# A four-layer network on eight cores: order of weight products, slab transfers and staging, and x laid in PSUM for the mixing

## The edit

Four things are changed. (1) Layer 0's mixing: TensorE lays each pair of slabs of x into its own PSUM bank by a product with the identity (`keep_x`), three of them ahead of the wait for the attention weights and the fourth behind the projection product; the four mixing products accumulate on top, ScalarE copies the sums to SBUF, and VectorE only takes statistics. (2) In layer 1, all of the third layer's weight products are formed and rounded earlier: product 2 ahead of slab 1's staging and product 3 in round 0; the combining steps follow in rounds 1 and 2. (3) In round `o` of 1 and later, VectorE stages slab `o+2` behind `scale_shift`, at the round's end; slab 2 is staged in round 0 as before. (4) SP issues slab `o`'s centre before the side rows of slab `o-1`.

```diff
--- before.py
+++ after.py
@@ -156,7 +156,7 @@
         ps_qkv, ps_f, ps_o, ps_out = bank[0:2], bank[2:6], bank[6], bank[7]
         ps_mean, ps_var = bank[7][:, 0:1], bank[7][:, 1:2]
         ps_att, ps_gram, ps_v = bank[0:3] + bank[5:6], bank[3], [bank[4], bank[6]]
-        ps_mix = [bank[6], bank[5]]
+        ps_mix = [bank[5], bank[2], bank[4], bank[6]]
         ps_lead, ps_lower, ps_sum = bank[0], [None, bank[1:3], bank[5:7]], bank[3:5]
 
         def sem(name):
@@ -435,14 +435,14 @@
                             move_rows(sp, phase, 0, 0)
                             move_rows(sp, phase, 0, 2)
                         if o >= 2:
+                            sp.wait_ge(parts, phase * PAIRS + o // 2 + 1)
+                            if o >= SLOTS:
+                                sp.wait_ge(conv_done, BLOCKS * ((phase - 1) * SLABS + o - SLOTS + 1))
+                            move_centre(sp, phase, o)
                             if o > 2:
                                 sp.wait_ge(staged, phase * SLABS + o)
                                 move_rows(sp, phase, o - 1, 0)
                                 move_rows(sp, phase, o - 1, 2)
-                            sp.wait_ge(parts, phase * PAIRS + o // 2 + 1)
-                            if o >= SLOTS:
-                                sp.wait_ge(conv_done, BLOCKS * ((phase - 1) * SLABS + o - SLOTS + 1))
-                            move_centre(sp, phase, o)
                             move_rows(sp, phase, o, 1)
                         if o == SLABS - 1:
                             sp.wait_ge(staged, phase * SLABS + o + 1)
@@ -685,14 +685,20 @@
 
             pe.wait_ge(att_dve, 1)
             pe.matmul(bank[0][0:C, 0:C], ones48[0:C, :], a2[0:C, :], start=True, stop=True).then_inc(att_pe, 1)
+            def keep_x(e):
+
+                if e == PAIRS - 1:
+                    pe.wait_ge(v_chan_ready, PAIRS)
+                pe.matmul(ps_mix[e][:, :], eye, x_pair(e), start=True, stop=False)
+
+            for e in range(PAIRS - 1):
+                keep_x(e)
             pe.wait_ge(att_dve, 3)
             pe.matmul(bank[1][0:CQ, 0:HALF], flat(attn[0:C]), w_projT[0:C, :], start=True, stop=True).then_inc(att_pe, 1)
+            keep_x(PAIRS - 1)
             pe.wait_ge(mix_ready, 1)
-
             for e in range(PAIRS):
-                pe.wait_ge(v_chan_ready, e + 1)
-                wait(pe, mix_added, e - 1)
-                pe.matmul(ps_mix[e % 2][:, :], flat(mix_w[0:CQ]), v_chan[0:CQ, e, :], start=True, stop=True).then_inc(mixed, 1)
+                pe.matmul(ps_mix[e][:, :], flat(mix_w[0:CQ]), v_chan[0:CQ, e, :], start=False, stop=True).then_inc(mixed, 1)
 
             def first_conv(l):
 
@@ -981,8 +987,11 @@
             act.wait_ge(att_act, 2)
             act.wait_ge(att_sub, 1)
             act.activation(a2[0:C, :], a1[0:C, :], ACT.Exp, bias=r4[0:C, :], scale=-1.0, accum_out=r1[0:C, :]).then_inc(att_exp, 1)
-            for slab, mixes in ((1, 1), (SLABS - 2, PAIRS)):
-                act.wait_ge(mix_added, mixes)
+            for e in range(PAIRS):
+                act.wait_ge(mixed, e + 1)
+                act.copy(x_pair(e), ps_mix[e][:, :]).then_inc(mix_added, 1)
+            act.wait_ge(mix_added, PAIRS)
+            for slab in (1, SLABS - 2):
                 act.copy(*halo(slab)).then_inc(halo_done, 1)
 
             def save_qkv(l, o, k):
@@ -1030,9 +1039,9 @@
                 if l == 0:
                     round_weights(2, 0)
                     round_weights(2, 1)
+                    round_weights(2, 2)
                 for o in range(SLABS):
                     if l == 0 and o == 1:
-                        round_weights(2, 2)
                         round_weights(2, 3)
                     run(normalise, l, o - 2)
                     run(save_qkv, l, o, 0)
@@ -1300,8 +1309,6 @@
                 dve.bn_stats(x_stats[half_of(o), o // 2, :], x_slab(o)).then_inc(x_stat, 1)
 
             for e in range(PAIRS):
-                dve.wait_ge(mixed, e + 1)
-                dve.tensor_tensor(x_pair(e), ps_mix[e % 2][:, :], x_pair(e), ALU.add).then_inc(mix_added, 1)
                 dve.wait_ge(mix_added, e + 1)
                 dve.bn_stats(x_stats[:, e, :], x_pair(e)).then_inc(x_stat, 1)
 
@@ -1397,18 +1404,21 @@
                 if l == 0:
                     build_product(2, 0)
                     build_product(2, 1)
+                    build_product(2, 2)
                 stage(l + 1, 1)
                 for o in range(SLABS):
                     if o == 0:
                         if l == 0:
+                            build_product(2, 3)
                             for n in range(2):
                                 then_wait(dve.tensor_copy(w_out[0:CQ, n, 0, :], w_outT[n][0:CQ, :]))
                                 then_wait(dve.tensor_tensor(w_out[0:CQ, n, 1, :], w_outT[n][0:CQ, :], w_out[0:CQ, n, 0, :].bitcast(F32), ALU.subtract))
+                    if o == 0:
+                        stage(l + 1, 2)
                     if l == 0 and o == 1:
-                        build_product(2, 2)
-                        build_product(2, 3)
                         build_combined(2, 0)
                         build_combined(2, 1)
+                        build_combined(2, 2)
                     run(residual, l, o - 3)
                     run(multiply, l, o - 1, 0)
                     run(multiply, l, o - 1, 1)
@@ -1416,12 +1426,8 @@
                     if o in (1, 3):
                         stage_pair(l + 1, (o + 3) // 2)
                     run(new_stats, l, o - 3)
-                    if o != 1 and o + 2 < SLABS:
-                        stage(l + 1, o + 2)
-                    if o + 2 == SLABS - 1:
-                        mask_ones(l + 1, SLABS - 1, STAGED - 1)
-                    if l == 0 and o in (2, 3):
-                        build_combined(2, o)
+                    if l == 0 and o == 2:
+                        build_combined(2, 3)
                     run(stats, l, o - 1)
                     run(moments, l, o - 1)
                     run(split_yt, l, o - 2)
@@ -1430,9 +1436,12 @@
                         multiply(l, FIRST_HALF, 1)
                         add_products(l, FIRST_HALF)
                     run(scale_shift, l, o - 1)
+                    if o and o + 2 < SLABS:
+                        stage(l + 1, o + 2)
                     if o == 1:
-                        stage(l + 1, 3)
                         mask_ones(l + 1, 3, 0)
+                    if o + 2 == SLABS - 1:
+                        mask_ones(l + 1, SLABS - 1, STAGED - 1)
 
                 low_last(l)
                 residual(l, SLABS - 3)
```

## What the kernel has to compute

```python
x = x + attention(_gn(x), ...)        # 1x1 + depthwise 3x3, channel attention, 1x1 projection
x = x + fft_layer(_gn(x), L1_...)     # see below
x = x + fft_layer(_gn(x), L2_...)
x = x + scan(_gn(x), ...)             # four directional recurrences with a 5-tap conv

def fft_layer(x, ...):
    hidden = _conv2d(x, w_hidden, b_hidden)                                  # 1x1
    qkv = _conv2d(hidden, w_dw, b_dw, groups=C6, padding='SAME')             # depthwise 3x3
    q, k, v = jnp.split(qkv, 3, axis=1)
    out = irfft2(rfft2(q 8x8 patches) * rfft2(k 8x8 patches))
    normed = (out - mu) / jnp.sqrt(var + EPS) * gamma + beta                 # over channels
    return _conv2d(v * normed, w_out, b_out)                                 # 1x1
```

## The kernel as it stood

| | before |
|---|---|
| time, median of 3 | 441.24 us |
| the profiled execution: its own time / span of its slowest core | 442.19 / 440.0 us |
| spans of the 8 cores | 435.4 to 440.0 us |
| TensorE matmul busy | 373.2 us (85%) |
| VectorE busy | 288.8 us (66%) |
| ScalarE / GpSimd busy | 193.7 / 193.2 us (44% each) |
| mean granted TensorE clock of this core | 0.908 |
| TensorE waits, 66 to 270 us: for VectorE's `yt_lo` ahead of the projection | 3.0 us in 3 waits, the longest 2.2 |
| the same, for GpSimd's `z` ahead of a transposition | 1.8 us in 2 waits, the longest 1.4 |
| the same, for ScalarE's `v_ring` ahead of a convolution | 1.0 us in 1 wait |

### One profiled run, no edit

One profiled execution on the slowest core, in us unless ns is written; L12 is line 12 of the kernel. 1 busy time (PEld: TensorE's weight loads), 2 busy tenths in 40 slices (PEclk: granted clock), 3 DMA queues, 4 the chain that ended last, 5 costly groups with the idle time before them and its releaser, 6 DMA issues. The chain is left out here.

```text
span 440.0 us, 13996 instructions; the slowest of 8 cores (435.4 to 440.0 us)
## 1 busy us (share of the span) xinstructions
PE 373.2 (85%) x5074; PEld 332.1 (75%) x5074; DVE 288.8 (66%) x1298; ACT 193.7 (44%) x614; POOL 193.2 (44%) x410
## 2 busy tenths in 40 slices
PE   0589795489799998578999998589999969999996
PEld 0578692288599997378889997278988858989884
DVE  6755944788566657753566657767777746777774
ACT  1534532447466655246576555266127770111110
POOL 4121000053457676124455555245555524555773
PEclk9998996699989999569999999569999985999999
DMA  6577630151312100043223100000000000000011
GB/s 171 167 171 185 165 121 0 25 121 42 84 34 67 39 0 2 0 94 69 56 60 75 30 1 1 1 4 4 4 6 4 4 3 3 4 5 4 22 30 31
DMA packets 16341, 21.01 MB, mean 48 GB/s; under 512 B 9584, under 2 KB 10624, under 8 KB 16240
## 3 DMA queue, kind: packets, MB, share of 16 engines
q1 hardware_dynamic: 13824, 12.38, 11.9%
q0 software_dynamic: 2016, 6.96, 5.8%
q10 hardware_dynamic: 432, 0.78, 0.7%
HBM read 7.72 MB, written 0.79 MB: 19 GB/s over the span
## 5 line engine op out<-in xcount | busy, mean ns | idle before, releaser
L820 PE MATMUL bank<-fronts,w_part 112*128 112x32 bf16 x2298 | 112.2, 182 | 8.8 <-DVE fronts L1498 4.7
L596 POOL TENSOR_TENSOR below<-fronts 112x64 f32<-112x64 f32 x260 | 75.6, 291 | 76.8 <-DVE fronts L1479 56.2
L820 PEld LDWEIGHTS bank<-fronts,w_part 112*128 112x128 bf16 x2298 | 88.9, 98 | 24.2 <-issue 3.3
L843 PE MATMUL bank<-fronts,w_part 112*128 112x64 bf16 (+1 forms) x1155 | 82.0, 199 | 0.0
L1479 DVE TENSOR_TENSOR fronts<-bank,below 112x32 f32<-112x32 f32 x514 | 73.8, 183 | 6.8 <-PE bank L820 3.3
L733 PE MATMUL bank<-w_conv,taps 128*128 128x288 f32 x504 | 77.0, 299 | 1.1 <-ACT v_ring L1000 1.0
L733 PEld LDWEIGHTS bank<-w_conv,taps 128*128 128x128 f32 x504 | 70.2, 188 | 2.5 <-ACT v_ring L1000 1.3
L522 POOL TENSOR_TENSOR qk_lo<-qk_now,qk_hi 128x384 fp32r<-128x384 f32 x30 | 31.0, 1039 | 53.5 <-ACT v_ring L1000 50.2
L843 PEld LDWEIGHTS bank<-fronts,w_part 112*128 112x128 bf16 x1155 | 53.9, 99 | 0.0
L860 PE MATMUL bank<-fronts,one_part 112*128 112x128 bf16 (+3 forms) x195 | 44.0, 232 | 0.8 <-ACTq L1094 0.6
L756 PE MATMUL bank<-qk_hi,dft 128*128 128x384 f32 (+1 forms) x144 | 39.1, 340 | 2.0 <-POOL qk_lo L522 1.3
(11 more groups left out here) (186 smaller groups left out, 661.7 us busy)
## 6 DMA issues: line engine op xcount, KB each, us to landing
taps<-xm SPq DMA_DIRECT2D x19, 160.0 KB, 2.5
taps<-xh SPq DMA_DIRECT2D x31, 80.0 KB, 2.2
raw<-in_raw_small POOLq DMA_DIRECT2D x2, 720.0 KB, 6.1
raw<-in_taps POOLq DMA_DIRECT2D x2, 720.0 KB, 6.5
taps<-xm SPq DMA_DIRECT2D x21, 63.0 KB, 2.7
taps_c<-taps SPq DMA_DIRECT2D x30, 40.0 KB, 2.0
raw<-in_taps POOLq DMA_DIRECT2D x2, 576.0 KB, 5.1
taps_c<-taps SPq DMA_DIRECT2D x30, 36.0 KB, 2.0
```

The lines of the kernel that those rows point to most:

```text
L596: pool.tensor_tensor(below[0:SPAN, s % BELOWS, at:, :], fronts[0:SPAN, s, at:2, 1:1 + U], upper(s, at, 2 - at)[:, :, 1:1 + U], ALU.subtrac ...
L820: mm = pe.matmul(out, w_part[part][0:SPAN, 3 * way + du, :], front[:, :, du:du + U], start=first and du == 0, stop=last and du == 2, skip_ ...
L843: pe.matmul(rest_out(m, part, len(piece)), w_part[order][0:SPAN, 3 * rest_way(run_, m, part) + du, :], front[:, :, du:du + U], start=order ...
```

## On the chip

New time over old: 0.9836, so faster.

The changed kernel takes 434.13 us (median of 4 runs, 433.28 to 435.15) against 441.40 us of the kernel before on the same chips (median of 4). The ratio is 0.9836, with a 95% interval of 0.9810 to 0.9861: 7.3 us less.

The account below looks back on a forecast made before the run. TensorE, standing still or running slowly for others in three places, was taken as the bound, so savings there reach the end: 3.5 (mixing) + 4.5 (layer 1) + 1.3 (layer 2) = 9.3 us, giving 432.0 us, range 429.0 to 437.0.

Parts of the forecast that it names:

- layer 1: Layer 1: staging wait gone, clock staying up, v_ring wait and small waits gone; 5.6 us, counted as 4.5 us saved.
- the mixing: Layer 0's mixing: identity products in TensorE's idle gap keep its clock up; statistics end near 77.6, 3.5 us saved.
- one wait in layer 1: Layer 1: VectorE's staging waits 2.90 us for slab 4's centre, TensorE then 2.22 us for the projection; the change removes it.
- a clock that stays up behind it: Layer 1, after the projection wait: TensorE ran 3.7 us at 0.55; the clock staying up gives about 1.6 us.
- a 1.0 us wait for `v_ring`: Layer 1, round 1: earlier weight products free ScalarE and remove this 1.0 us wait.
- Layer 2: Layer 2: the same staging waits 1.95 us and feeds the wait for z and a small one; 1.3 us saved.
- a 1.4 us wait of TensorE for `z`: Layer 2: this 1.4 us wait is fed by the staging's 1.95 us wait; part of the 1.3 us saved.
- The way to the other side: Some twelve rounds: side rows land late, 1.2 us each, 14.4 us, giving 446.3 us; slower by over 0.5%: 0.04.
- The scan: The scan, after the layers: untouched by the change.

## Review

### Why the prediction was nearly right: layer 1 carried it, the mixing gave a third of its share

Forecast were 432.0 us and 9.3 us saved; measured are 434.13 us and 7.3 us saved. The main cause of the gain is one wait in layer 1, which was read rightly; the term that was mis-sized is the mixing.

**The main cause.** In round 2 of layer 1 VectorE stood still for slab 4's centre, the transfer that brings the slab it is to stage (2.90 us on the slowest core), with the statistics of slab 1 queued behind it, and TensorE, which needs what follows these statistics for its projection, stood still for 2.22 us because of it. The change removed this twice: SyncE gives centres ahead of side rows, and VectorE stages at the end of its round. With both put back the kernel took 438.04 us, 3.9 us more than the changed one, and VectorE's wait was back with 2.35 us. With the transfer order alone put back it took 433.92, with the staging alone 434.47: either cure suffices. That is slightly over half of the 7.3 us.

**Layer 1: 4.5 us forecast, 5.4 measured** (102.16 to 96.76 us between the aggregations of channel statistics, median core). The forecast counted the end of this wait, a clock that stays up behind it, and a 1.0 us wait for `v_ring` gone with the earlier weight products. Of the 5.4, 3.2 came back with both orders put back, and 1.0 with the weight products put back. The remaining 1.2 us was not isolated by a run of its own, but the clock accounts for most of it. In the kernel before, the granted clock fell to 0.50 behind TensorE's wait of 2.0 to 2.2 us on seven of the eight cores; their layer 1 took 102.21 us in the median, and 101.11 on core 5, where it did not fall. With both orders put back the wait was 1.4 to 1.6 us and the clock fell on two cores only, with 1.1 us between these and the others again. So the low clock cost about 1.1 us on a core that had it (an estimate from this comparison of cores), where the forecast put 1.6, and most cores are free of it already with both orders put back. The step on the 1.0 us wait for `v_ring` (ScalarE's copies for the convolution) is not borne out as told: putting the weight products back cost 1.0 us in the layer and 0.55 us in the time (434.68 against 434.13, intervals overlapping), without that wait showing on any core.

**The mixing: 3.5 us forecast, 1.3 measured; this is the step that failed.** The forecast had TensorE's clock stay up once products with the identity filled part of its idle time; that held on cores 2 and 3 alone. Between the third identity product and the projection product TensorE still stood still for 1.85 us; then the granted clock was 0.57 to 0.58 for some 4 us on core 5, and the stretch took 12.86 us on six cores against 11.17 and 11.16 on the two where it stayed at 1.00. The kernel before took 14.18. With two more products that nobody reads in the gap the stretch was 11.16 or 11.17 us on all eight cores and the time 432.48 us, so the lost 1.7 us are the clock's: the same fourth identity product took 2.07 us on core 5 and 1.12 on core 2. The Trainium skill, "TensorE: Matmul & The Clock Gate", Part 1, says that "the default state is throttled, and activity releases the throttle"; core 5's trace agrees, as its clock fell behind idle time and came back to 1.00 while TensorE worked without a break. Where the clock stayed up the forecast's sizes were right: on core 2 the last statistics ended at 77.66 us, where 77.6 was forecast. Of the other 0.5 us missing from the forecast, 0.4 is that it was read from the slowest core before, with 14.55 us there, where the median core had 14.18. With the mixing alone put back the kernel took 435.29 us, 1.2 us more than the changed one.

**Layer 2: 1.3 us forecast, 1.05 measured, for another reason in part.** The forecast hung most of it on a 1.4 us wait of TensorE for `z`. The wait in the row it was read from lies at 175 us, in layer 1; layer 2 has one like it at 274 us. Both are at the end of their layer, have nothing to do with the staging, and are still there, with 1.4 us each. What went is the two small waits for `yt_lo` and `qk_lo` behind the staging, 0.2 to 0.3 and 0.5 us on every core; with both orders put back they are there again and layer 2 was 0.7 us longer (98.05 against 97.33 us). With SyncE's order alone put back layer 2 was shorter still, 96.87 us, so in this layer the later staging made the gain and the earlier centres cost some 0.4 us. From the waits view alone a wait should not be placed: it gives sums over a stretch, not where they lie.

**The way to the other side** was that the side rows of each slab land late in each of some twelve rounds. For slabs 2 to 7 it did not happen: no core of the changed kernel waited for their side rows in either layer. At slab 1 it did, at a small size: the new transfer order lengthened TensorE's wait for that slab's side rows from nothing to 0.7 us in layer 1 and from 1.2 to 1.6 us in layer 2 (median core). With the order alone put back these waits were 0.0 and 1.2 us. The trace shows slab 3's centre given by SyncE before slab 1's side rows, from GpSimd's queue, have landed; how the one holds up the other is not shown. The scan took 157.2 us in both.

### What to carry to other kernels

A wait in the middle of an in-order engine costs what is queued behind it; look for the DMA wait that sits ahead of work another engine is hungry for, and either start the transfer earlier or move the wait behind that work: one of the two is enough, and a change that does both will show little when only one is undone. A transfer that is started earlier can make another one late: here the centres given first cost up to 0.4 us in layer 2, and with only the later wait the kernel was as fast (433.92 us against 434.13). When products are moved into a gap of TensorE to keep its clock, count the gap that is left: here 1.85 us were enough to lose the clock on six cores of eight, and two throwaway products brought it back. Measure such stretches on every core between the same two instructions, as the slowest core alone mixes them with luck.

### What the runs showed of the hardware

The loss by the clock came in two clear sizes: with identical instructions the mixing stretch took either about 11.17 or 12.86 us, and across the profiled executions of the changed kernel and of the four variants that keep its mixing and its gap the number of cores with the short one was 2, 4, 4, 3 and 1 of 8. An idle time of 1.85 us on TensorE was thus followed by a fall of the granted clock on some cores and none on others, in one and the same execution. In layer 1, behind a wait of 2.0 to 2.2 us, it fell on seven of eight cores, and behind one of 1.4 to 1.6 us on two of eight. The 1.7 us between the two sizes of the mixing stretch can also explain why variants that differ only in layer 1 can differ by a microsecond in the time of the slowest core.

ScalarE copied 128x512 elements of f32 from PSUM in 0.59 us, and an identity product of 128x512 in f32 took about 0.9 us at the upper clock (2.84 us for three): laying x in PSUM by TensorE and copying the sum by ScalarE costs VectorE nothing, where its own addition took 0.69 us a pair.
